# Attention steps of a transformer layer: the turn of the next keys ahead of the third head's scores

### What does this kernel compute?

```python
q = rmsnorm(q, q_rms_w)
k = rmsnorm(k, k_rms_w)
scores = jnp.einsum('bthd,bshd->bhts', q, k) * scale + bias[None]
scores = jnp.where(causal[None, None], scores, -jnp.inf)
attn = jax.nn.softmax(scores, axis=-1)
y = jnp.einsum('bhts,bshd->bhtd', attn, v)
y = rmsnorm(y, subln_w)
y = y.transpose(0, 2, 1, 3).reshape(B, T, H * D)
return y @ Wproj
```

### Which lines change?

In every step but the very last one, TensorE waits for the normalised keys of the next step and turns them ahead of the scores of the third head (`score(2)`), where it did so behind them. The first third of the V projection then follows the scores.

```diff
                     pe.wait_ge(y_normed, n + 1)
                     attend(0)
                     turn_probs(1)
+                    if ahead:
+                        pe.wait_ge(k_normed, n + 2)
+                        turn(kt_ps, kn, k_turned)
                     score(2)
                     if not ahead:
                         project_y(0)
                     if ahead:
-                        pe.wait_ge(k_normed, n + 2)
-                        turn(kt_ps, kn, k_turned)
                         project(v_ps, 2, xb, wp, 0, 4)
                     attend(1)
                     turn_probs(2)
```

### What did one profiled run look like?

One profiled execution on the slowest core, in us unless ns is written; L12 is line 12 of the kernel. 1 busy time (PEld: TensorE's weight loads), 2 busy tenths in 40 slices (PEclk: granted clock), 3 DMA queues, 4 the chain that ended last, 5 costly groups with the idle time before them and its releaser, 6 DMA issues. The chain is left out here.

```text
span 1469.7 us, 26490 instructions
## 1 busy us (share of the span) xinstructions
PE 1425.4 (97%) x7946; PEld 1204.1 (82%) x7947; DVE 772.0 (53%) x1813; ACT 727.4 (49%) x1633; POOL 414.4 (28%) x409
## 2 busy tenths in 40 slices
PE   7999999999999999999999999989999989999994
PEld 5888888888888888888888888878888877888883
DVE  6555655555555655555565565545555563333334
ACT  5565655655656555556565565622222223333334
POOL 1222121212122212122122121103233445335475
PEclk9999999999999999999999999999999999999998
DMA  5242333232323333223323335433348445675699
GB/s 179 75 128 93 107 97 124 86 114 85 115 93 107 109 113 102 98 92 108 103 97 126 95 107 177 145 112 137 130 124 215 133 173 208 244 263 194 209 205 236
DMA packets 86547, 200.45 MB, mean 136 GB/s; under 512 B 15856, under 2 KB 16496, under 8 KB 83184
## 3 DMA queue, kind: packets, MB, share of 16 engines
q1 hardware_dynamic: 75728, 149.66, 31.5%
q0 software_dynamic: 10784, 50.36, 12.2%
HBM read 160.05 MB, written 92.62 MB: 172 GB/s over the span
## 5 line engine op out<-in xcount | busy, mean ns | idle before, releaser
L375 POOL TENSOR_TENSOR small<-small,half 128x4 f32<-128x4 f32 x193 | 194.7, 1009 | 770.0 <-DVE small L404 770.0
L503 DVE CUSTOM_DVE_ANT_0 logit<-score_ps,bias 128x128 f32<-128x128 f32 (+3 forms) x256 | 124.8, 488 | 156.7 <-PE score_ps L629 117.7
L309 ACT ACTIVATE prob<-logit,small 128x128 f32<-128x128 f32 (+3 forms) x256 | 144.2, 563 | 119.1 <-DVE small L503 115.3
L642 PEld LDWEIGHTS y_ps<-vs,prob_t 128*128 128x128 f32 x1280 | 175.0, 191 | 20.4 <-issue 3.7
L642 PE MATMUL y_ps<-vs,prob_t 128*128 (+1 forms) x1280 | 184.8, 275 | 0.3 <-DVE x_now L408 0.3
L316 ACT ACTIVATE prob_t<-prob_ps 128x128 f32<-128x128 f32 (+3 forms) x256 | 111.5, 436 | 54.5 <-PE prob_ps L635 53.4
L870 ACT ACTIVATE yt_hi<-turn_ps,subln 128x512 fp32r<-128x512 f32 x60 | 41.0, 688 | 154.8 <-PE turn_ps L1164 154.8
L635 PE MATMUL prob_ps<-ident,prob 128*128 128x128 f32 x640 | 112.6, 274 | 2.4 <-ACT prob L309 2.2
L568 PE MATMUL k_ps<-w_hi,x_hi 128*128 (+1 forms) x256 | 103.8, 405 | 6.4 <-DVE w_lo L443 6.4
L568 PE MATMUL v_ps<-w_hi,x_hi 128*128 (+1 forms) x256 | 106.5, 416 | 0.0
L568 PE MATMUL v_ps<-w_hi,x_lo 128*128 (+1 forms) x256 | 106.3, 415 | 0.0
(11 more groups left out here) (245 smaller groups left out, 3406.8 us busy)
## 6 DMA issues: line engine op xcount, KB each, us to landing
slots_x<-in_zeros SPq DMA_DIRECT2D x64, 512.0 KB, 5.4
y_scratch<-x_now SPq DMA_DIRECT2D x65, 256.0 KB, 3.0
x_raw<-in_x_t SPq DMA_DIRECT2D x64, 256.0 KB, 2.9
slots_y<-in_zeros SPq DMA_DIRECT2D x64, 256.0 KB, 5.2
y_raw<-y_scratch SPq DMA_DIRECT2D x14, 1024.0 KB, 5.9
w_raw<-in_w_experts POOLq DMA_DIRECT2D x7, 2048.0 KB, 8.3
w_hi<-in_w_experts POOLq DMA_DIRECT2D x7, 2048.0 KB, 13.3
w_raw<-in_w_all SPq DMA_DIRECT2D x16, 768.0 KB, 6.5
```

The source lines that it names most:

```text
L309: nc.scalar.activation(prob[:, 0:width], logit[:, 0:width], ACT.Exp, scale=-1.0, bias=least[:, h:h + 1], accum_out=row_sum[:, (i % 2) * HG ...
L375: nc.gpsimd.tensor_tensor(r, ms, half[:, :], ALU.pow).then_inc(ready, 1)
L503: nc.vector.tensor_tensor_reduce(out=logit[:, 0:width], in0=score_ps[:, 0:width], in1=bias[:, h, T - width:T], scale=1.0, scalar=3e38, op0 ...
L642: mm = nc.tensor.matmul(y_ps[:, h * D:(h + 1) * D], prob_t[:, j * P:(j + 1) * P], one(vs[:, bass.ds(now, 1), j, h * D:(h + 1) * D]), start ...
```

### What were the times without the change?

| | before |
|---|---|
| time, median of 3 (lowest to highest) | 1469.9 us (1468.97 to 1472.49) |
| the profiled execution's own time | 1471.34 us |
| its span in the profile | 1469.7 us |
| PE busy | 1425.4 us (97%) |
| DVE busy | 772.0 us (53%) |
| ACT busy | 727.4 us (49%) |
| POOL busy | 414.4 us (28%) |
| granted TensorE clock, mean | 0.995 |

### What did the forecast say?

TensorE was taken to bound the attention steps. Waits of 47 x 0.25 = 11.8 us, plus up to 1.6 us for the keys, summed to about +12 us: 1482 us, in 8 of 10 cases 1474 to 1489 us.

### Faster or slower?

Change in run time: +0.53%.

| | before | after |
|---|---|---|
| time, median of the runs taken beside each other | 1471.57 us (6 runs) | 1478.39 us (6 runs, 1477.42 to 1482.65) |
| ratio, 95% interval | | 1.0053 (1.0040 to 1.0066) |
| span in the profile | 1469.7 us | 1475.7 us |
| PE busy | 1425.4 us | 1430.6 us |
| one batch of the attention (4 steps), median of 13 | 58.44 us | 58.87 us |

The account below looks back on a forecast made before the run.

Parts of the forecast that it names:

- Alternating between f32 transposes and rounded matmuls: TensorE's attention steps: rows show no switch cost; opposite case, 0.09 us saved 47 times, 1466 us; faster by over 0.3%: 0.07.
- The scores come 0.44 us later: Third head's scores in the attention steps: moved behind four transposes of 0.11 us each, so 0.44 us later.
- TensorE waits for it, in 47 steps, and wins nothing back: End of the third head's chain: TensorE waits in 47 steps, with no idle time to win it back.
- The wait is likeliest 0.25 us, between 0.16 and 0.44 us, in each of the 47 steps: TensorE's wait for the third head's chain: 47 x 0.25 = 11.8 us, with bounds of 7.5 and 20.7 us.
- the lower bound: TensorE's wait for the third head's chain: at least 0.16 us a step, 7.5 us over 47 steps.
- the way of the signal: Between ScalarE's sum read and TensorE taking it: an unsized part of the 0.28 us of room.
- look alike: Attention steps with 256 and 384 keys: claimed to be like the 512-key step, with 0.28 us of room.
- In the first step of a batch the late scores cost nothing, the keys' wait up to 0.1 us: First steps: VectorE still busy, so late scores cost nothing; normalised keys' wait 0 to 0.1 us in 16 steps, up to 1.6 us.
- 1482 us, 1474 to 1489 us, slower with a chance of 0.80: Whole kernel: 1482 us, 8 of 10 cases 1474 to 1489 us; slower by over 0.3% 0.80, within 0.3% 0.13.

### Why was the prediction right, and which of its terms was too large?

The main cause of the measured 7.8 us: the moved turn stands between the turn of the second head's probabilities and the third head's scores, and delays these by its own length, 0.44 us. They begin a chain over VectorE (logits) and ScalarE (exponentials and their sum) at whose end TensorE takes the third head's probabilities. In the three later steps of each batch TensorE's weight load for this stood 0.22 to 0.31 us behind the chain's end before the change, which was the room; after it TensorE waits for the chain, and the load stands 0.05 us behind its end. The steps with 256, 384 and 512 keys grow from 13.50 to 13.65, from 15.53 to 15.67 and from 16.96 to 17.12 us, 0.45 us in a batch, and 16 batches make 7.2 us. With one more V matmul (0.23 us) put between the third head's scores and the turn of its probabilities, and the turn of the keys kept where the change has it, the kernel took 1470.1 us against 1471.8 us before, and the steps 13.51, 15.54 and 16.94 us. With the turn of the keys left where it was and two V matmuls (0.47 us) taken out of the same place it took 1482.1 us: less room alone brings the same loss.

Point by point:

- *Alternating between f32 transposes and rounded matmuls (scores and projections, sums of a high and a low part) costs nothing, so the new order saves nothing.* Right. Four transposes and the matmuls around them take the same from start to start in both orders, and with three more alternations in each of 63 steps the kernel took 1472.9 us against 1471.8 us (ratio 0.9995 to 1.0019), where 0.09 us for each would have made 17 us.
- *The scores come 0.44 us later.* Right: VectorE's idle time ahead of the logits went from 0.81 to 1.26 us in a step with 512 keys. In steps with 256 keys it is less: the logits start 0.74 us behind the start of the scores after the change and 0.86 us before, as VectorE was still busy with the sum of squares of Q; the chain gave up 0.12 us of the delay there.
- *TensorE waits for it, in 47 steps, and wins nothing back.* Right, shown by the step times above and by the weight load, which now stands 0.05 us behind the sum's read in every step.
- *The wait is likeliest 0.25 us, between 0.16 and 0.44 us, in each of the 47 steps.* This term was mis-sized. A step grew by 0.14 to 0.16 us, the lower bound or just under it, so that 11.8 us became about 7 us. In a step with 512 keys the prediction took part of the 0.28 us of room, from the sum's read to the weight load, as the way of the signal, which can't be used. That way is only 0.05 us: so far behind the sum's read the load stands in every step in which TensorE waits for it. And the prediction overlooked that the room is longer than from sum to weight load: in an unbroken stream the load starts 0.11 us ahead of its matmul, which gives the matmul 0.39 us behind the sum, 0.34 us of it free. So the matmul started only about 0.10 us late (0.44 less 0.34 us). About 0.06 us come behind it: from the turn of four blocks to the next scores it is 0.413 us in place of 0.356 us (medians); likely its first load, which no longer runs ahead, is what costs them. Together that is 0.16 us, as measured. So the lower bound came out by luck: 0.44 less 0.28 us leaves out 0.06 us of room and 0.06 us of cost behind the wait. The steps with 256 and 384 keys, which the prediction took to look alike, had 0.22 and 0.31 us from sum to load. The same two parts make 0.12 us of the 0.15 us there with 256 keys and 0.13 us of the 0.14 us with 384; what the rest is, stays open.
- *In the first step of a batch the late scores cost nothing, the keys' wait up to 0.1 us.* The first half is right. That step took 12.45 us before and 12.44 us after: VectorE turns to the third head's logits only behind other work, 1.11 us after the scores' start before and 0.67 us after the change, which is the same moment. TensorE waited for the chain there even before the change. The keys' wait cost nothing in the medians; once, in the first step of the trace, TensorE stood 0.29 us for them.
- *1482 us, 1474 to 1489 us, slower with a chance of 0.80.* The measured 1478.4 us lies in the range, 3.6 us below the forecast. The rise was 7.8 us by the ratio (6.8 us between the medians) in place of about 12 us, through the one term; the kernel before, measured again beside it, took 1471.6 us in place of the 1469.9 us that the forecast started from, which hid 1.7 us of the miss.

The Trainium skill, "TensorE: Matmul & The Clock Gate", Part 2: What happens when you issue a matmul, states that TensorE can pull a weight load ahead of matmuls that are still in flight, if it goes to the background buffer or to row groups that don't conflict. The trace agrees where it streams (the first load of the turn starts 0.11 us ahead of its matmul, while the record of the sums over the values still runs). Where the turn has to wait, the traces show load and matmul starting together.

### What carries over to other kernels?

Between two blocks on a saturated engine, read from the trace how long the chain over the other engines is that starts with the first and ends at the second; work moved out from between them costs about its own length less the room, even though it is neither added nor removed. Measure the room from the end of the chain to the start of the matmul, less the 0.05 us that a signal took here. A longer record or an odd pitch beside it need not be a cost, and was none here: add up starts over the whole stretch before you believe in a penalty that a new order could save.

### What did the runs show of the hardware?

- A f32 transpose of 128x128 takes a slot of 0.11 us and a rounded 128x128x512 matmul one of 0.23 us at a granted clock of 1.00, alternated one by one or in blocks. The first rounded matmul behind a transpose is recorded 0.09 us early and as much longer (0.48 in place of 0.39 us).
- Waits of about 0.10 us in front of a matmul appeared neither as idle time nor among the waits of the profile: TensorE's busy time rose by 5.2 us over the span with the same 7946 instructions. A sign of them is the weight load, 0.11 us ahead of the matmul when it streams and level with it when it waited.
- From the read of a sum on ScalarE to the weight load on TensorE that waited for it, it took 0.05 us in every step.
- A wait cost more than its own length: behind a late start of about 0.10 us, a turn of four blocks took 0.06 us longer up to the next matmul.
